# The key bias of a second cross attention: two one-row products against one product of 64 rows

**Trace summary.** One profiled execution on the slowest core, in us unless ns is written; L12 is line 12 of the kernel. 1 busy time (PEld: TensorE's weight loads), 2 busy tenths in 40 slices (PEclk: granted clock), 3 DMA queues, 4 the chain that ended last, 5 costly groups with the idle time before them and its releaser, 6 DMA issues.

```text
span 2687.9 us, 54722 instructions
## 1 busy us (share of the span) xinstructions
PE 2465.0 (92%) x16858; PEld 1707.7 (64%) x16858; DVE 1986.1 (74%) x2978; ACT 1652.3 (61%) x4971; POOL 1785.6 (66%) x979
## 2 busy tenths in 40 slices
PE   6898999999999999999997888699999999999798
PEld 4566767777777777777764666455555555555555
DVE  4355898888888888888889356568787887877554
ACT  3334766667666666666763113278888888888411
POOL 1044788888888888888886212398888888888200
PEclk9699999999999999999999999699999999999899
DMA  4001000000000000000001200100000000000100
GB/s 144 0 32 35 13 24 18 24 24 19 24 19 24 19 24 18 24 24 18 18 10 41 73 8 1 31 21 19 16 19 19 17 19 16 19 19 2 74 4 11
DMA packets 51489, 66.12 MB, mean 25 GB/s; under 512 B 4852, under 2 KB 48312, under 8 KB 49720
## 3 DMA queue, kind: packets, MB, share of 16 engines
q1 hardware_dynamic: 51224, 62.79, 7.8%
HBM read 58.85 MB, written 3.93 MB: 23 GB/s over the span
## 4 chain that ended last, share of the span: by engine, by line
PE 72%; DVE 13%; issue 6%; ACT 6%; POOL 2%; DVEq 1%; DMA 0%; SPq 0%; ACTq 0%; POOLq 0%
PE PS L753 10%; PE PS L680 8%; PE PS L682 8%; PE PS L681 8%; PE PS L790 8%; PE PS L564 5%; PE PS L815 3%; PE PS L1129 3%; PE PS L769 3%; PE PS L744 2%; DVE big L1704 2%; PE PS L880 2%; PE PS L734 2%; DVE ssr L1664 2%; DVE big L1771 2%
## 5 line engine op out<-in xcount | busy, mean ns | idle before, releaser
L2202 POOL TENSOR_TENSOR rkr<-ssr,nhalf 125x16 f32<-125x16 f32 x192 | 640.1, 3345 | 123.6 <-DVE ssr L1755 121.9
L2185 POOL TENSOR_TENSOR rkr<-vek,nhalf 125x16 f32<-125x16 f32 x192 | 597.3, 3111 | 17.9 <-issue 2.0
L680 PE MATMUL PS<-w_hi,c_hi 128*125 128x512 f32 x960 | 491.5, 512 | 13.2 <-ACT c_hi L1312 5.0
L1664 DVE TENSOR_REDUCE ssr<-big 125x4 f32<-125x512 f32 x448 | 297.3, 681 | 175.9 <-ACT big L1264 172.8
L682 PE MATMUL PS<-w_hi,c_lo 128*125 128x512 f32 x960 | 380.8, 397 | 0.0
L681 PE MATMUL PS<-w_lo,c_hi 128*125 128x512 f32 x960 | 380.2, 396 | 0.0
L1270 ACT ACTIVATE xT<-PS 125x128 f32<-125x128 f32 x640 | 181.4, 283 | 250.2 <-PE PS L682 249.1
L1264 ACT ACTIVATE big<-PS 125x512 f32<-125x512 f32 x448 | 273.0, 615 | 95.8 <-DVE ssr L1664 94.5
L753 PE MATMUL PS<-big,keyT 128*125 (+3 forms) x768 | 324.8, 545 | 0.6 <-ACT big L1299 0.6
L1693 DVE TENSOR_TENSOR big<-big 125x896 f32<-125x896 f32 (+1 forms) x264 | 289.5, 1097 | 15.1 <-ACT big L1299 10.3
L1326 ACT ACTIVATE big<-big 125x896 f32<-125x896 f32 (+1 forms) x288 | 275.7, 958 | 17.9 <-DVE big L1771 13.9
(11 more groups left out here) (290 smaller groups left out, 5258.4 us busy)
## 6 DMA issues: line engine op xcount, KB each, us to landing
big<-in_ctxT_dram SPq DMA_DIRECT2D x128, 187.5 KB, 2.4
big<-in_ctx_dram SPq DMA_DIRECT2D x64, 187.5 KB
big<-in_w_dram SPq DMA_DIRECT2D x1, 2560.0 KB, 9.1
big<-in_wq_x_dram SPq DMA_DIRECT2D x1, 2048.0 KB, 8.2
big<-in_wo_x_dram SPq DMA_DIRECT2D x1, 2048.0 KB, 16.9
vo_out<-vo SPq DMA_DIRECT2D x1, 2048.0 KB, 6.3
vo<-vo_out SPq DMA_DIRECT2D x1, 2048.0 KB, 7.7
big<-in_factors_dram SPq DMA_DIRECT2D x1, 2048.0 KB, 8.7
```

The lines of the kernel that those rows point to most:

```text
L680: pe.matmul(out, l_hi, r_hi, start=True, stop=False)
L1664: dve.tensor_reduce(ssr[0:CR, t % 2, 4 * n:4 * n + 4], sqr[0:CR, (sum(SUMS[:t]) + i) % 2, :].rearrange("p (h d) -> p h d", h=4), AX.X, ALU ...
L2185: pool.tensor_tensor(rkr[0:CR, t % 6, :], vek[0:CR, t % 2, :], nhalf[0:CR, 0:H], ALU.pow)\
L2202: pool.tensor_tensor(rkr[0:n_rows, t % 6, :], ssr[0:n_rows, t % 2, :], nhalf[0:n_rows, 0:H], ALU.pow)\
```

**Old kernel.**

- time, median of 3: 2686.92 us (2686.19 to 2689.51)
- time of the profiled execution: 2689.84 us
- its span in the profile: 2687.9 us
- TensorE matmul (PE) busy: 2465.0 us (92%)
- TensorE weight load (PEld) busy: 1707.7 us (64%)
- VectorE (DVE) busy: 1986.1 us (74%)
- ScalarE (ACT) busy: 1652.3 us (61%)
- GpSimd (POOL) busy: 1785.6 us (66%)
- chain that ended last: PE 72%, DVE 13%, issue 6%, ACT 6%, POOL 2%

**Task.**

```python
def _ln(t, w, b):
    m = jnp.mean(t, axis=-1, keepdims=True)
    v = jnp.var(t, axis=-1, keepdims=True)
    return (t - m) * jax.lax.rsqrt(v + EPS) * w + b
...
y_main = y[:, :-DCA, :]
...
kv = jnp.concatenate([y_main @ Wk + bk, y_main @ Wv + bv], axis=-1)
kv = kv.reshape(b, s2, H, 2 * HD)
k = _ln(kv[..., :HD], kn_w, kn_b)
v = kv[..., HD:]
```

**Change tried.** The bias and its selector now occupy 64 partitions. Rows 0 to 31 of the right side (`b_rows`) hold the rounded (high) bias in every row, rows 32 to 63 the low part. The left side (`b_sel`) is zero but for rows 0 and 32, which are ones, so that one product adds the high and the low part together. ScalarE prepares this once before the stage: a cast of 64 rows instead of one, an activation that writes zeros, and two copies of one row. TensorE waits once for them ahead of the stage. VectorE subtracts on 32 rows instead of one.

```diff
@@ -178,8 +178,8 @@
         c_hi, c_lo = (sb(n, [P, C], F32R) for n in ("c_hi", "c_lo"))
         q_hi, q_lo = (sb(n, [P, 2, W], F32R) for n in ("q_hi", "q_lo"))
 
-        b_hi, b_lo = (w[0:1, 2 * D:3 * D] for w in (w_hi, w_lo))
-        ones_r = w_hi[0:1, 3 * D:3 * D + P]
+        b_rows = w_hi[0:64, 2 * D:3 * D]
+        b_sel = w_hi[0:64, 3 * D:3 * D + P]
         keyT = sb("keyT", [P, 3, KC, CR])
         bk_x1 = sb("bk_x1", [P, D])
         lncol = sb("lncol", [P, 6])
@@ -731,8 +731,7 @@
                 n_rows = rows_in(1, t)
                 bank = t % 2
                 three_passes(PS[0:n_rows, bank, :], tile_of(t, n_rows), (w_hi[:, 0:2 * D], w_lo[:, 0:2 * D]))
-                pe.matmul(PS[0:n_rows, bank, 0:D], ones_r[:, 0:n_rows], b_hi, start=False, stop=True, skip_group_check=True)
-                pe.matmul(PS[0:n_rows, bank, 0:D], ones_r[:, 0:n_rows], b_lo, start=False, stop=True, skip_group_check=True)\
+                pe.matmul(PS[0:n_rows, bank, 0:D], b_sel[:, 0:n_rows], b_rows, start=False, stop=True, skip_group_check=True)\
                     .then_inc(pe_k1.sem, 1)
 
             def keys_1T(b, t):
@@ -1088,6 +1087,7 @@
             tiles(NT // G - 1, False)
             wait(pe, dve_q1m, NT - 1)
             pe.wait_ge(dve_wlo, 3)
+            pe.wait_ge(act_whi, 6)
             wait(pe, dve_x, 5 * NT - 1)
             pe.wait_ge(pool_init, 19)
             pe.matmul(PS[:, 4, 0:QW], ident[:, :], un, start=True, stop=True)
@@ -1438,8 +1438,11 @@
             act.wait_ge(dve_setup, 13)
             act.copy(w_hi[:, 0:D], wk_x1).then_inc(act_whi, 1)
             act.wait_ge(dve_setup, 22)
-            act.copy(b_hi, bk_x1[0:1, :]).then_inc(act_whi, 1)
-            act.copy(ones_r, ones[0:1, :]).then_inc(act_whi, 1)
+            act.copy(b_rows, bk_x1[0:64, :]).then_inc(act_whi, 1)
+            act.activation(b_sel, ones[0:64, :], ACT.Copy, scale=0.0).then_inc(act_whi, 1)
+            act.wait_ge(act_whi, 4)
+            for row in (0, 32):
+                act.copy(b_sel[row:row + 1, :], ones[row:row + 1, :]).then_inc(act_whi, 1)
             norm_T((4, 5), 2 * NT, to=xT_mix)
             for n in range(2):
                 act.wait_ge(dve_kd, 2 * n + 1)
@@ -1930,7 +1933,8 @@
                 dve.tensor_reduce(ss1a[:, n, :], sq1a[:, n, :].rearrange("p (h d) -> p h d", h=H), AX.X, ALU.add)\
                    .then_inc(dve_kd, 1)
             dve.wait_ge(act_whi, 4)
-            dve.tensor_tensor(b_lo, bk_x1[0:1, :], b_hi.bitcast(F32), ALU.subtract).then_inc(dve_wlo, 1)
+            low = b_rows[32:64]
+            dve.tensor_tensor(low, bk_x1[32:64, :], low.bitcast(F32), ALU.subtract).then_inc(dve_wlo, 1)
             dve.tensor_tensor(w_lo[:, D:2 * D], wv_x1, w_hi[:, D:2 * D].bitcast(F32), ALU.subtract)
             dve.tensor_tensor(w_lo[:, 0:D], wk_x1, w_hi[:, 0:D].bitcast(F32), ALU.subtract).then_inc(dve_wlo, 1)
             for n in range(4):
```

**Outcome.** New time over old: 0.9927, so faster.

With the change the kernel takes 2670.34 us (median; 2666.8 to 2672.7), beside 2688.22 us for the kernel before in the same comparison: a ratio of 0.9927, 95% interval 0.9914 to 0.9941. That is 17.9 us less by the medians, and 15.9 to 23.1 us less by the ratio's interval; 2669 us had been forecast.

The account below looks back on a forecast made before the run. TensorE was taken to bound the second cross attention. From 2686.9 us, 23 us saved less 1 us of setup and 4 us given back made 18 us, so 2669 us, range 2655 to 2678 us.

Parts of the forecast that it names:

- 192 x 0.12 = 23 us: Second cross attention, TensorE: removing the second bias product from 192 tiles saves 0.12 us each, 23 us in all.
- the first product's cost above its columns: Remaining bias product: 0.17 us extra from changing 128 rows to one; 64 rows expected to keep about 0.3 us in total.
- a kernel whose 64 rows load behind the running product: Bias product, rival: 64 rows load hidden as 128 rows do, taking away 0.17 us more, about 2645 us; no separate chance.
- Its own 0.17 us: First bias product's extra time in the chain of waits beyond 0.12 us for 256 columns, read as the row change.
- 4 us as lost: Second cross attention: 4 us of the gain given back, with TensorE waiting for VectorE's keys and GpSimd almost without room.
- these pauses nearly all near the change of batch: GpSimd's 99.4 us of waiting, claimed to lie nearly all near the change of batch and to let it catch up.
- 1 us had been allowed: Setup far from the stage, run once: larger casts and three further small ScalarE instructions, 1 us allowed.

**Why the forecast of 2669 us was right, and what in it was not.**

**The cause of the gain.** Adding the key bias with one product in place of two takes a stream of 256 columns, 0.12 us, from each of 192 tiles on the engine that bounds the stage, TensorE. Its busy time in the stage fell by 22.2 us, where 192 x 0.12 = 23 us had been forecast; the measured time fell by 17.9 us. With the second one-row product (the bias's low part) simply dropped from the kernel before, it took 2672.4 us against 2670.3 us, and an undisturbed batch of twelve tiles took 46.51 us against 46.48 us: the 64 rows and the selector contribute nothing to the speed, they only let one product carry both parts.

**The product that stays keeps its price.** The forecast said that the first product's cost above its columns came from changing the row count, and that 64 rows would pay it as one row does. Both held. The product adds 0.31 us to the chain of waits after the change; one row added 0.29 us in the tile that the forecast read, and 0.31 us in others. Its weight load takes 180 ns (median) against 178 ns for one row and 185 ns for 128 rows. By the Trainium skill, TensorE: Matmul & The Clock Gate, LDWEIGHTS, a load goes by columns and not by rows; the three medians, all for 125 columns, agree (the last tile of a batch has 109). With the product widened to 128 rows, the count of the products ahead of it, it added 0.12 us and the kernel took 2652.6 us. The dear part is thus going from 128 rows to few, 0.19 us a tile (the forecast had read 0.17), and it is the same for 1 and for 64 rows. The weight loader shows it too: it stands 0.37 us before a product of 1 or 64 rows and isn't seen to stand before one of 128. The forecast had named a kernel whose 64 rows load behind the running product, at about 2645 us: 64 rows don't do that, 128 rows do. Its own 0.17 us would have made 192 x 0.17 = 33 us, and so 2636 us; the 9 us between weren't accounted for, and the 128 rows show that more than that is given back.

**What was given back: the size was nearly right, half of the reason wrong.** The forecast took 4 us as lost, to VectorE's waits and to GpSimd, which needs 3.4 us of a tile of 3.5 us; no sum led to the 4 us. The time in the stage in which TensorE isn't busy rose by 5.2 us. It went into three places of each batch of twelve tiles: before two transposes that wait for VectorE's scaled keys (0.98 to 1.10 us, 1.27 to 1.39 us) and before one weighting of values that waits for ScalarE (0.27 to 0.38 us). Each grew by one bias product. They lie around the change of batch, in chains that go through other engines. The first of these three waits reads as follows in the chain of waits of the kernel before, for a later batch:

```profile
2118.86 1.52 PE PS L753 x4
...
2120.47 0.92 ACT big L1299
...
2121.50 0.06 DVE big L1693
...
2122.51 0.43 DVE big L1762
```

The scores leave TensorE, ScalarE copies them, VectorE takes their maximum and only then, in its fixed order, scales the keys; TensorE in the meantime does the next tile's projection and bias and an older tile's values, and then stands (0.98 us). A product taken out of that stretch only makes it stand sooner. So of twelve products a batch nine count: 9 x 0.115 = 1.04 us, and an undisturbed batch went from 47.52 to 46.48 us. Sixteen times that is 16.6 us, near the 17.0 us by which the stage is shorter; over all batches the gain is less even, as single batches are held up by pauses and a lower clock of their own.

GpSimd has no part in it. With its power (3.41 us a tile) replaced by a multiplication (0.74 us), which leaves out the reciprocal root, the batch stayed at 46.5 us and TensorE's waits for the keys at 33.8 against 33.7 us. GpSimd makes good its nearly full row in the pauses that it has anyway: after the change it stands 81.6 us for VectorE between 1800 and 2450 us. The forecast had these pauses nearly all near the change of batch. In the kernel before they lie all over it: between 2060 and 2102 us, most of a batch, GpSimd stands seven times, for 0.49 to 2.06 us. It does cost time where the stage fills and empties: the edit took 13 us off the median, and the traces show 10.1 us of it there (4.2 us in the stage, 5.9 us behind it). The kernel before pays that as well, so it doesn't bear on the change.

**The setup.** 1 us had been allowed for larger casts and three more instructions on ScalarE. It can't be told from these traces: the first bias product runs at 1745.7 us before and at 1745.5 us after, but at 1734.6 to 1743.2 us in four other traces, one of which has the setup of the kernel before and starts at 1738.4 us.

**How much of the nearness is luck.** The parts of the sum were 23 us saved, 4 us given back and 1 us of setup; the traces show 22.2 us, 5.2 us and no setup that can be seen. The errors nearly cancel, and the interval of the measured gain, 15.9 to 23.1 us, is far wider than the 1.3 us between forecast and median.

**How far the same reasoning reaches.** It slipped in the next step. From the widening to 128 rows 30 us more were expected, by holding two of twelve tiles as lost; TensorE's busy time in the stage did fall by 38 us (684.6 to 646.7), but the time fell by only 17.8 us. The old waits grew by the full saving again and new ones came, 50 in place of 32 for the scaled keys: an undisturbed batch went from 46.48 to 45.35 us, 1.1 us of 2.3 us. GpSimd was tried there too and wasn't the reason (batches of 45.34 us with the multiplication and of 45.35 us with the power). How VectorE's and ScalarE's work would have to be ordered for the rest to arrive wasn't tried.

**What to carry to other kernels.**

Price a removed instruction by what it adds to the chain of waits (0.12 us here) and not by its record (0.27 us), and then go through one period of the pipeline and cross out those copies that stand ahead of a wait whose chain began earlier: they only lengthen the wait (three of twelve here, about half after the next step). An engine that is nearly as busy as the bound one isn't thereby the next limit; look at which engine the bound one waits for, and where. And where a small product stands between full-height ones, giving it their 128 rows, filled with zeros, can be cheaper than giving it few: here 2652.6 us against 2670.3 us.

**What the hardware showed that was not expected.**

A product of 256 columns costs 0.31 us between products of 128 rows when it has 1 or 64 rows, and 0.12 us when it has 128, though 126 rows of that selector are zero. GpSimd's power of 16 elements in each of up to 125 partitions takes 3.4 us on average, a multiplication in its place 0.74 us. The power's length swings between 2.9 and 5.9 us, and the smaller form is the slower one: 4.89 us on average for 109 partitions, 3.27 us for 125; with the multiplication it is 2.21 us against 0.61 us.
